# Routed experts: tokens placed by one-hot products and gathered per tile, in place of 32 scattered transfers

## The diff under test

SyncE now writes the normed rows into `rows_x` in token order, a quarter at a time, as soon as each quarter is normed. VectorE splits each slot number into a block (slot // 128) and a row (slot % 128), and makes two one-hot tables per group of tokens: one of 128 x 64, multiplied by the token's number, and one of 128 x 128. TensorE multiplies and sums them in 32 products, which gives the token of each of the 8,192 slots as `source`; a slot without a token gets token 0. GpSimd then gathers the rows of each tile from `rows_x` into `xr` by two indirect transfers of 128 rows, the first two tiles at once and every later one when its buffer has been transposed. The table of zeros, its memset in the trunk and its eight transfers go.

```diff
-def trunk(nc, a, X, ident, rows_x):
+def trunk(nc, a, X, ident):
...
-            sp.wait_ge(zeros_set, 1)
-            for part in rows_x.rearrange("(n t p) d -> n p t d", t=ZT, p=P):
-                sp.dma_start(part, zeros[:]).then_inc(zeros_out, 16)
-            sp.wait_ge(zeros_out, rows_x.shape[0] // (ZT * P) * 16)
...
-            pool.memset(zeros[:], 0.0).then_inc(zeros_set, 1)
...
+        SH = slots // P
...
+        in_block = s.sb("in_block", [P, NT, SH], F16)
+        id_block = s.sb("id_block", [P, CH, NT, SH], F16)
+        in_row = s.sb("in_row", [P, CH, NT, P], F16)
+        source = s.sb("source", [P, SH], U32)
...
+        pS = pY[0][:].rearrange("p t d -> p (t d)")[:, NT * E:NT * E + SH]
...
                 sp.dma_start(tri[:], a["c_tri"]).then_inc(m["c_in"], 16)
+                sp.dma_start(count_row[:], a["c_count"].partition_broadcast(P)).then_inc(m["c_in"], 16)
+                sp.dma_start(token[:], a["c_token"]).then_inc(m["c_in"], 16)
+            for g in range(NG):
+                sp.wait_ge(m["xn_done"], g + 1)
+                sp.dma_start(rows_x.rearrange("(t p) d -> p t d", p=P)[:, four(g), :], xn[:, four(g), :]).then_inc(m["rows_out"], 16)
             sp.wait_ge(m["eid_done"], 1)
...
-                if b == 0:
-                    sp.wait_ge(m["sent"], 16 * CH * NT)
-                if b >= 2:
-                    sp.wait_ge(m["x_turned"], upto(tile, 1, -1))
-                sp.dma_start(xr[j][:], rows_x.rearrange("(n t p) d -> n p t d", t=ST, p=P)[bass.ds(i * 2 + b, 1)]
-                             .rearrange("o p t d -> p (o t) d")).then_inc(x_in[j], 16)
...
-            pool.wait_ge(m["slot_done"], 1)
-            for t in range(NT):
-                for n in range(CH):
-                    pool.indirect_dma_start(rows_x, bass.IndirectOffsetOnAxis(slot[:, n, t:t + 1], 0), xn[:, t, :], None).then_inc(m["sent"], 16)
+            pool.wait_ge(m["source_done"], 1)
+            pool.wait_ge(m["rows_out"], 16 * NG)
+            for n in range(NS):
+                if n >= 2:
+                    pool.wait_ge(m["x_turned"], n - 1)
+                for t in range(ST):
+                    pool.indirect_dma_start(xr[n % 2][:, t, :], None, rows_x,
+                                            bass.IndirectOffsetOnAxis(source[:, n * ST + t:n * ST + t + 1], 0)).then_inc(x_in[n % 2], 16)
...
+            dve.wait_ge(m["slot_done"], 1)
+            dve.tensor_scalar(slot_q[:], slot[:], P.bit_length() - 1, None, ALU.logical_shift_right).then_inc(m["parted"], 1)
+            dve.tensor_scalar(slot_r[:], slot[:], P - 1, None, ALU.bitwise_and).then_inc(m["parted"], 1)
+            dve.wait_ge(m["parted"], 2)
+            dve.tensor_copy(slot_qf[:], slot_q[:]).then_inc(m["parted"], 1)
+            dve.tensor_copy(slot_rf[:], slot_r[:]).then_inc(m["parted"], 1)
+            dve.wait_ge(m["parted"], 4)
+            for n in range(CH):
+                step_(dve.tensor_tensor(in_block[:], count_row[:, 0:SH].unsqueeze(1).to_broadcast([P, NT, SH]),
+                                        slot_qf[:, n, :].unsqueeze(2).to_broadcast([P, NT, SH]), ALU.is_equal))
+                step_(dve.tensor_tensor(id_block[:, n], in_block[:], token[:].unsqueeze(2).to_broadcast([P, NT, SH]), ALU.mult))
+                dve.tensor_tensor(in_row[:, n], count_row[:].unsqueeze(1).to_broadcast([P, NT, P]),
+                                  slot_rf[:, n, :].unsqueeze(2).to_broadcast([P, NT, P]), ALU.is_equal).then_inc(m["one_hot"], 1)
+            dve.wait_ge(m["placed"], 1)
+            dve.tensor_copy(source[:], pS).then_inc(m["source_done"], 1)
...
+            for n in range(CH):
+                pe.wait_ge(m["one_hot"], n + 1)
+                for t in range(NT):
+                    ins = pe.matmul(pS, in_row[:, n, t, :], id_block[:, n, t, :], start=n == 0 and t == 0, stop=n == CH - 1 and t == NT - 1)
+            ins.then_inc(m["placed"], 1)
...
-                pe.wait_ge(x_in[j], upto_half(tile, 16))
+                pe.wait_ge(x_in[j], upto_half(tile, 16 * ST))
...
-        rows_x = nc.dram_tensor("rows_x", (slots, D), F32, kind="Internal").ap()
+        rows_x = nc.dram_tensor("rows_x", (N, D), F32, kind="Internal").ap()
```

More of the change, by code:

```diff
@@ L149, in trunk @@
         rows_in = [s.sem(f"rows_in{g}") for g in range(NG)]
-        ZT = 8
-        zeros = s.sb("zeros", [P, ZT, D])
-        zeros_set, zeros_out = s.sem("zeros_set"), s.sem("zeros_out")
         arow_ready = s.sem("arow_ready")
@@ L1737, in routed_experts @@
         slot = s.sb("slot", [P, CH, NT], U32)
+        SH = slots // P
+        count_row = s.sb("count_row", [P, P])
+        token = s.sb("token", [P, NT])
+        slot_q = s.sb("slot_q", [P, CH, NT], U32)
+        slot_r = s.sb("slot_r", [P, CH, NT], U32)
+        slot_qf = s.sb("slot_qf", [P, CH, NT])
+        slot_rf = s.sb("slot_rf", [P, CH, NT])
+        in_block = s.sb("in_block", [P, NT, SH], F16)
+        id_block = s.sb("id_block", [P, CH, NT, SH], F16)
+        in_row = s.sb("in_row", [P, CH, NT, P], F16)
+        source = s.sb("source", [P, SH], U32)
         eidf = s.sb("eidf", [P, NS])
@@ L1754, in routed_experts @@
         turned_x = [pT[:], pH[0][:].rearrange("p n u t -> p n (u t)")]
+        pS = pY[0][:].rearrange("p t d -> p (t d)")[:, NT * E:NT * E + SH]
         pX = pT[:, 0, :].rearrange("p (c t) -> p c t", c=KD)
         names = ("g_in c_in consts st mvd va rs xn_done turned xhi_done xlo_done g_split logits pre_w steps asteps "
-                 "tri_done chosen_done ranked slot_done eid_done sent x_turned thi_done tlo_done uph_done upl_done dnh_done dnl_done "
+                 "tri_done chosen_done ranked slot_done eid_done rows_out parted one_hot placed source_done x_turned thi_done tlo_done uph_done upl_done dnh_done dnl_done "
                  "h_done a_done hf_done hhi_done hlo_done y_done yo_done").split()
@@ L1929, in _ @@
                                      op1=ALU.subtract).then_inc(m["g_split"], 1)
-            dve.wait_ge(m["c_in"], 32)
+            dve.wait_ge(m["c_in"], 64)
             dve.tensor_copy(tri16[:], tri[:]).then_inc(m["tri_done"], 1)
@@ L2647, in constants @@
         "c_iota": np.arange(32, dtype=f),
+        "c_count": np.arange(P, dtype=f),
+        "c_token": np.arange(N, dtype=f).reshape(NT, P).T.copy(),
         "c_tri": (j < i).astype(f),
@@ L2673, in tower @@
         slots = (16 + 2 * N // SLOTS) * SLOTS
-        rows_x = nc.dram_tensor("rows_x", (slots, D), F32, kind="Internal").ap()
+        rows_x = nc.dram_tensor("rows_x", (N, D), F32, kind="Internal").ap()
         rows_y = nc.dram_tensor("rows_y", (slots, D), F32, kind="Internal").ap()
-        trunk(nc, a, X, ident, rows_x)
+        trunk(nc, a, X, ident)
         rotary_attention(nc, a, X, ident, ident16)
```

## The program it belongs to

```python
h = _L0_tok_ref(x, ...)                                   # trunk, 4 layers
h = h + _L0_attn_ref(_layernorm(h, axis=-1), ...)
h = h + _L0_ffn_ref(_layernorm(h, axis=-1), ...)          # routed experts
h = h + _L1_attn_ref(_layernorm(h, axis=-1), ...)
h = h + _L1_ffn_ref(_layernorm(h, axis=-1), ...)

def _L0_ffn_ref(hidden_states, w_gate, w_gate_proj, w_up_proj, w_down_proj):
    E, K = 16, 2
    x = hidden_states.reshape(-1, h)
    probs = jax.nn.softmax(x @ w_gate, axis=-1)
    topk_vals, topk_idx = jax.lax.top_k(probs, K)
    routing_weights = topk_vals / jnp.sum(topk_vals, axis=-1, keepdims=True)
    out = jnp.zeros_like(x)
    for e in range(E):
        we = jnp.sum(jnp.where(topk_idx == e, routing_weights, 0.0), axis=-1)
        g = x @ w_gate_proj[e]
        u = x @ w_up_proj[e]
        y = u * jax.nn.silu(g) @ w_down_proj[e]
        out = out + we[:, None] * y
    return out
```

## Where the time went without the edit

| what | value |
|---|---|
| time, median of 3 runs | 2783.96 us (2782.14 to 2784.81) |
| the profiled execution's own time | 2784.11 us |
| its span in the trace | 2782.3 us |
| busy share of TensorE, VectorE, ScalarE, GpSimd | 78%, 57%, 48%, 12% |
| mean granted TensorE clock | 0.88 |
| TensorE busy from 1306 to 1350 us | 0.00 us of 44 |
| TensorE busy from 1400 to 1600 us | 189.61 us of 200 |
| operation that waited longest at the first tile | transpose into `moe_pT`, 54.79 us, until the load of `moe_xr` |

### Its profile

The page is one execution under the profiler, slowest core; times in us unless marked ns, Lnnn a source line. Parts: engine busy times, 40 slices in busy tenths (PEclk is TensorE's granted clock), DMA queues, the critical chain, the costliest instruction groups (busy, mean ns, idle before and its releaser), DMA issues. The chain is left out here.

```text
span 2782.3 us, 40782 instructions
## 1 busy us (share of the span) xinstructions
PE 2162.9 (78%) x15418; PEld 1333.2 (48%) x15418; DVE 1575.7 (57%) x2680; ACT 1327.9 (48%) x2252; POOL 333.4 (12%) x368
## 2 busy tenths in 40 slices
PE   2888788893788888882599953665469999999998
PEld 1665556662212322121488842444236656566665
DVE  3556455558878768825377756877453333333332
ACT  1545454442357726771366632544235544444453
POOL 3000000003000500002200024244410000000000
PEclk9999989996679978995799986776569999999999
DMA  4010101300000000001577742000020000000000
GB/s 118 1 37 1 38 1 37 122 1 22 1 1 1 1 1 1 1 1 38 188 237 239 229 133 62 1 1 1 1 62 31 31 2 31 32 31 1 31 1 31
DMA packets 117817, 125.02 MB, mean 45 GB/s; under 512 B 33352, under 2 KB 95246, under 8 KB 117518
## 3 DMA queue, kind: packets, MB, share of 16 engines
q1 hardware_dynamic: 105104, 103.83, 12.2%
q0 software_dynamic: 3840, 10.49, 1.3%
q10 hardware_dynamic: 8704, 8.39, 0.9%
HBM read 99.62 MB, written 23.07 MB: 44 GB/s over the span
## 5 line engine op out<-in xcount | busy, mean ns | idle before, releaser
L1511 ACT ACTIVATE moe_hf<-moe_pH,moe_b 128x512 f32<-128x512 f32 x256 | 174.1, 680 | 360.9 <-PE moe_pH L1642 360.0
L1001 DVE TENSOR_REDUCE attn_qa<-attn_pair 128x1 f16<-128x1024 f32 x256 | 303.8, 1223 | 67.6 <-PE attn_pair L1225 66.8
L904 ACT ACTIVATE attn_arena<-attn_spare 128x512 f32<-128x512 f32 x512 | 269.5, 605 | 95.0 <-PE attn_spare L1252 94.6
L1601 DVE TENSOR_TENSOR moe_hlo<-moe_hf,moe_hhi 128x512 f16<-128x512 f32 x256 | 177.0, 691 | 193.1 <-ACT moe_hhi L1520 191.7
L1658 PE MATMUL moe_pY<-moe_e_hi,moe_hhi 128*128 128x256 f16 x1024 | 279.1, 273 | 0.0
L1661 PE MATMUL moe_pY<-moe_e_hi,moe_hlo 128*128 128x256 f16 x1024 | 279.1, 273 | 0.0
L1660 PE MATMUL moe_pY<-moe_e_lo,moe_hhi 128*128 128x256 f16 x1024 | 279.1, 273 | 0.0
L1640 PE MATMUL moe_pH<-moe_xhi,moe_e_hi 128*128 128x512 f16 x512 | 197.7, 386 | 31.3 <-ACT moe_hf L1511 14.0
L1225 PE MATMUL attn_pair<-attn_kT,attn_qT 64*128 64x512 f16 x512 | 185.8, 455 | 23.6 <-DVE attn_qa L1001 12.8
L1588 DVE SCALAR_TENSOR_TENSOR X<-moe_pY,moe_we,X 128x256 f32<-128x256 f32 x128 | 53.1, 477 | 260.5 <-PE moe_pY L1661 260.5
L1641 PE MATMUL moe_pH<-moe_xlo,moe_e_hi 128*128 128x512 f16 x512 | 197.1, 385 | 0.0
(11 more groups left out here) (395 smaller groups left out, 4915.4 us busy)
## 6 DMA issues: line engine op xcount, KB each, us to landing
moe_up_raw<-in_L_ffn_w_gate_proj SPq DMA_DIRECT2D x32, 512.0 KB, 5.1
moe_up_raw<-in_L_ffn_w_up_proj SPq DMA_DIRECT2D x32, 512.0 KB, 6.5
moe_dn_raw<-in_L_ffn_w_down_proj SPq DMA_DIRECT2D x32, 512.0 KB, 3.8
moe_e_raw<-in_L_ffn_W SPq DMA_DIRECT2D x16, 1024.0 KB
trunk_w_raw<-in_L_tok_w SPq DMA_DIRECT2D x10, 1024.0 KB
rows_x<-trunk_zeros SPq DMA_DIRECT2D x8, 1024.0 KB, 11.1
moe_xr<-rows_x SPq DMA_DIRECT2D x32, 256.0 KB, 6.5
rows_y<-moe_yo ACTq DMA_DIRECT2D x32, 256.0 KB, 6.1
```

The lines of the kernel that those rows point to most:

```text
L904: act.activation(prob[:, n % NP, :], bank[4 + n % NS], ACT.Exp).then_inc(m["exp_done"], 1)
L1001: dve.tensor_reduce(qa[:, t, h, MX, 0:1], slot("max", i, u)[:], AX.XY, ALU.max, negate=True).then_inc(m["mx_done"], 1)
L1511: act.activation(hf[:, f % NH, :], pH[:, f % 2, :], ACT.Relu, scale=1.0 / WS, bias=b1[:, bass.ds(i * 2 + e, 1), f]).then_inc(m["hf_done"], 1)
L1601: dve.tensor_tensor(hlo[:, n, f, :], hf[:, f % NH, :], hhi[:, n, f, :], ALU.subtract).then_inc(m["hlo_done"], 1)
```

## Timing with the edit

Run time went down by 1.3%.

| | before | after |
|---|---|---|
| time, median of 4 runs | 2784.39 us (2782.14 to 2787.15) | 2748.58 us (2747.47 to 2749.55) |
| ratio after / before | | 0.9871, 95% interval 0.9854 to 0.9888 |
| span of the traced execution | 2782.3 us | 2745.9 us |
| start of the copy that writes the slot numbers to first transpose of a tile (handover) | 45.5 us | 17.5 us |
| first transpose to the last tile's last transpose | 271.4 us | 269.3 us |

The account below looks back on a forecast made before the run. GpSimd's 32 scatters, within 45.4 us from slot numbers to first transpose, were taken as the bound. A new chain of 9.5, about 1, 2.5 and 5 us, about 18 us, saves some 27 us: 2757 us, range 2750 to 2768 us.

Parts of the forecast that it names:

- GpSimd's 32 scatters in front of the first tile: Between slot numbers and first tile: scatters issued one after the other, 1.29 us each, hold TensorE idle for 45.4 us.
- the new chain: From slot numbers to first tile: tables, small operations, products and gathers replace the wait, in all about 18 us.
- The one-hot tables on VectorE: In the new chain: two passes, each two tables of 1024 (1.2 us each) and one of 2048 (2.3 us), 9.5 us.
- The small operations: In the new chain: four small operations and the waits between them, about 1 us.
- The last products and the copy to `source`: In the new chain: half of the 32 products hide behind the second pass; the rest and the copy cost about 2.5 us.
- the first tile's two gathers with their landing: End of the new chain: two gathers at 1.29 us and a landing of 2.8 us, about 5 us.
- the tiles would keep their pace: Routed tiles: two gathers take 2.6 us of GpSimd per tile of nearly 9 us, issued about two tiles ahead, costing nothing.
- The late gathers: Routed tiles: gathers land late among weight loads, 1.2 us for each of 31 tiles, 37 us, about 2794 us; slower 0.03.
- the sum: Whole kernel: first tile starts some 27 us earlier and nothing else counts, giving 2757 us.
- zeroing the slots would not count: Ahead of the routed stage: zeroing lay beside a busy trunk, so taking it away gains nothing.

Follow-up runs that it names:

- the eighth: The changed kernel with two VectorE comparisons of 1024 numbers added behind the routed stage's last add: 2763.9 us, a single run.
- small additions: The changed kernel with the zeros put back (2753.04 us), or with one (2751.4 us) or two (2763.9 us) VectorE comparisons behind the routed stage's last add.

## Review

### Why the prediction was right in its mechanism and too high in its time

- **That GpSimd's 32 scatters in front of the first tile bound the kernel there was right, and taking them out is the main cause of the gain.** From the start of the copy that writes the slot numbers to the first transpose of a tile the traces show 45.5 us before and 17.5 us after, 28.1 us; about 27 us had been forecast. With nothing but the 32 scatters put back in front of the gathers the kernel took 2784.1 us, against 2784.0 us for the kernel before in the same comparison.
- **The terms of the new chain held.** The chain was forecast at 18 us and took 17.5 us. The one-hot tables on VectorE were put at 9.5 us and took 9.5 us (1305.04 to 1314.57 us). The small operations ahead of them took 0.8 us, where 1 us was allowed. The last products and the copy to `source` took 1.35 us instead of 2.5 us, and the first tile's two gathers with their landing 5.7 us instead of 5 us; the first gather was busy for 1.83 us, where the median of the 64 is 0.94 us.
- **That the tiles would keep their pace was nearly right.** They became 2.1 us shorter in 271.4 us. TensorE waited for rows only at the first tile, 6.0 us. About 0.9 us of the difference lies between the first and the second tile's transposes: 1351.49 to 1359.18 us before, 1321.66 to 1328.46 us after. There a product of 256 columns drops from 0.42 to 0.27 us at 1327.4 us, 5.8 us behind the first transpose, where before it still took 0.42 us at 1358.96 us, 7.5 us behind it. TensorE had been idle for the whole wait before, while after it had done the 32 one-hot products shortly ahead; that this is why the products became fast sooner was not tried. The other 1.2 us lie behind: from the second tile's first transpose to the last tile's first one 263.4 us pass before, 262.2 us after and 262.3 us with the 32 scatters put back. So they go with the gathers per tile or with the weight loads that now run ahead of them, and not with the short handover; which of the two it is was not separated.
- **The late gathers, named as the way to a slower kernel, did not happen.** The fear was 1.2 us of waiting in each of 31 tiles. TensorE waited for rows at the first tile alone, and in full flow it was busy for 189.9 of 200 us, against 189.6 us before.
- **The step that failed is the sum.** It took about 27 us off the time before, which made 2757 us, and put every stage outside the routed one at nothing; for the later stages it gave no reason. Handover and tiles give 30.2 us, which from 2784.4 us makes 2754.2 us, inside the range of 2750 to 2768 us. The traced difference was 36.4 us, because the other stages came out 6.3 us shorter: the trunk and attention 1.7 us, the retention stage 4.0 us and the rest 0.6 us. The largest of these can come without the change: the kernel before, unchanged, took 328.8 us in the retention stage in a second trace and 332.8 us in the first, with the same 1728 products, TensorE's busy time being 175.0 and 180.3 us and its mean granted clock 0.70 and 0.68. The Trainium skill says of the gate on TensorE's clock, on the page "TensorE: Matmul & The Clock Gate", section "Part 1: The HAM clock gate (the "warmup" mystery)", that its window runs freely and does not reset when a kernel starts, so the slow products of one kernel vary from run to run. The two traces of before agree with that, by 5.3 us of TensorE's time in this stage. The kernel after, with only the zeros put back, took 332.4 us there. The start of the routed stage lay between 1262.9 and 1266.1 us in seven traces, in no order with the change, and at 1275.3 us in the eighth.
- **That the time fell just outside the range was partly luck.** The first comparison gave 2748.6 us, 1.4 us below the range. A second set of four runs of the same kernel had a median of 2750.9 us, 0.9 us inside it.
- **That zeroing the slots would not count was right as far as it was tested.** With the memset and the eight transfers back the kernel took 2753.0 us against 2750.9 us beside it, and 3.6 us of its trace lie in the retention stage. The trunk's lead of 1.7 us stood before the transfers began and was the same behind them, and in a second trace of the kernel before it was 0.2 us.
- **What stays open.** In medians the kernels lie 35.8 us apart in the first comparison and 33.0 us in the second (2783.95 and 2750.92 us), and the run with the scatters back lies 33.2 us above after, so 3 to 6 us beyond handover and tiles come back in each. The retention stage showed both of its lengths in the kernel before, and in the changed kernel both the short one and, with small additions, the long one. Whether the shorter one is met more often when the handover is short, or whether a few runs fell that way, is not settled by eight traces. The mean granted clock alone does not say which length comes: the kernel after had 0.69 in a short one, and with the zeros put back 0.70 in a long one.

### What to carry to other kernels

A row of transfers that one engine issues ahead of all tiles cost its full length here, 32 times 1.29 us from start to start; what counts is to let the first tile need only its own transfers, and to spread the others over the tiles, where the idle GpSimd issued them at no cost that the trace shows. A short chain of small tables and products on engines that would wait anyway can buy that: 17.5 us of chain replaced 45.5 us of issuing. And before a range is given, a kernel whose TensorE clock changes level often deserves a few traces of itself: one stage that the change does not touch moved here by 4 us between two traces of the same kernel, about half of the 8.4 us by which the forecast missed.

### What the runs showed of the hardware

- **A stage showed two lengths and, in eight traces, nothing between.** The retention stage, with a mean granted clock of 0.68 to 0.70, took 328.8 to 328.9 us in three traces and 332.4 to 332.8 us in five. In one of the five it had started 1.4 us later behind the last add than in the changed kernel as it is, and the delay did not show in its length; among the three short ones the kernel before started it 1.1 us earlier than the kernel after, and that did not show either. So a small gain or loss ahead of such a stage need not come out as it went in.
- **Gathers by GpSimd beside full tiles were nearly free.** The 64 of them kept GpSimd busy for 0.94 us each in the median, like the 0.96 us of the scatters while TensorE stood still, although the transfer engines were busy for 0.78 of the time. From issue to landing they took 6.0 us in the median, where SyncE's loads of the same rows had taken 6.5 us.
